# Forward product of the input stage in 64x64 tiles, and the output stage's 192 channels as 128 + 64

## The diff under test

Input stage: GpSimd makes the token sums of chunks 1, 3, 5, 6 and 7 of image 0 and all of image 1; VectorE those of chunks 0, 2 and 4. The forward product, whose constant is block diagonal (or block antidiagonal) in 64x64 blocks, leaves out the zero blocks: it is made of four products of 64x64, two for each half. Output stage: channels 0 to 127 of the inverse product go to 128 partitions; channels 128 to 191 of the chunk's first 256 tokens go to partitions 0 to 63 and those of the last 256 to partitions 64 to 127. VectorE copies 128x256 elements for 96x512. The projection works on each half chunk: a product over 128 rows, then one over 64 rows, on the upper or the lower half of the array. `w2` is laid out to fit, its last 64 rows twice.

```diff
+    ADDED_BY_DVE, ADDED_BY_POOL = [(0, 2, 4), (1, 3, 5, 6, 7) + tuple(range(NCH, 2 * NCH))]
...
-            for half in range(2):
-                sp.wait_ge(added[half], NCH // 2)
+            for half, chunks in enumerate((ADDED_BY_DVE, ADDED_BY_POOL)):
+                sp.wait_ge(added[half], sum(k < NCH for k in chunks))
                 stand_apart(sp, passed)
             sp.dma_start(xt, xv[0, 1]).then_inc(loaded[1], 16)
...
-               .then_inc(added[k % 2], 1)
+               .then_inc(added[k in ADDED_BY_POOL], 1)
...
-                if k % 2 == 1:
+                if k in ADDED_BY_POOL:
                     if k == 1:
                         pool.wait_ge(added[0], 1)
                     add_tokens(pool, nc.gpsimd, k)
...
-                if at and at[1] % 2 == 0:
+                if at and at[1] in ADDED_BY_DVE:
                     add_tokens(dve, nc.vector, at[1])
...
                     wait(pe, relued, c * 2 + 2)
+                    wait(pe, fcopied, c * 2)
+                    stand_apart(pe, passed)
                     for hf in range(2):
-                        wait(pe, fcopied, c * 2 - 1 + hf)
-                        stand_apart(pe, passed)
                         hidden = h0[:, k % 3, hf, :, :].rearrange("p a c -> p (a c)")
-
-                        mm(ps_f[:, hf, 0:2 * DI], f1[:, hf, :], hidden).then_inc(four, 1)
+                        for line in range(2):
+                            rows, to = slice(64 * line, 64 * line + 64), slice(64 * (line ^ hf), 64 * (line ^ hf) + 64)
+                            ins = mm(ps_f[to, hf, 0:2 * DI], f1[rows, hf, to], hidden[rows])
+                        ins.then_inc(four, 1)
...
-        ysb = sb("b3_y", [C, 2, 2, TC])
+        ysb = sb("b3_y", [128, 2, TC])
+        ysb_hi = sb("b3_y_hi", [128, 2, TC // 2])
...
-        ps_y = pb("b3_ps_y", [C, 2, TC])
-        ps_o = pb("b3_ps_o", [C, TC])
+        ps_yo = pb("b3_ps_yo", [128, 3, TC])
+        ps_y, ps_y_hi = ps_yo[:, 0, :], ps_yo[:, 1, 0:TC // 2]
+        ps_o = ps_yo[0:C, :, :].rearrange("c k n -> c (k n)")[:, 3 * TC // 2:5 * TC // 2]
...
-                    nc.scalar.activation(ysb[:, k % 2, 0, :], ps_y[:, 0, :], ACT.Copy).then_inc(y0, 1)
+                    nc.scalar.activation(ysb[:, k % 2, :], ps_y, ACT.Copy).then_inc(y0, 1)
...
-                    nc.vector.tensor_copy(ysb[:, k % 2, 1, :], ps_y[:, 1, :]).then_inc(y1, 1)
+                    nc.vector.tensor_copy(ysb_hi[:, k % 2, :], ps_y_hi).then_inc(y1, 1)
...
-                    for hf in range(2):
-                        for a in range(4):
-                            ins = mm(ps_y[:, hf, a * 128:(a + 1) * 128], dd[:, b, 4 * j + a, hf * C:(hf + 1) * C],
-                                     fi[:, :])
+                    for a in range(4):
+                        mm(ps_y[:, a * 128:(a + 1) * 128], dd[:, b, 4 * j + a, 0:128], fi[:, :])
+
+                    wait(pe, scaled, c)
+                    for a in (0, 2, 1, 3):
+                        to, cols = slice(64 * (a // 2), 64 * (a // 2) + 64), slice(128 * (a % 2), 128 * (a % 2) + 128)
+                        ins = mm(ps_y_hi[to, cols], dd[:, b, 4 * j + a, 128:DI], fi[:, :])
                     ins.then_inc(inversed, 1)
...
-                    wait(pe, scaled, c)
-                    mm(ps_o[:, :], w2[:, 0, :], ysb[:, k % 2, 0, :], True, False)
-                    mm(ps_o[:, :], w2[:, 1, :], ysb[:, k % 2, 1, :], False, True).then_inc(mixed, 1)
+                    sides = slice(0, TC // 2), slice(TC // 2, TC)
+                    for side in sides:
+                        mm(ps_o[:, side], w2[:, 0, :], ysb[:, k % 2, side], True, False)
+                    for n, side in enumerate(sides):
+                        rows = slice(64 * n, 64 * n + 64)
+                        ins = mm(ps_o[:, side], w2[rows, 1, :], ysb_hi[rows, k % 2, :], False, True)
+                    ins.then_inc(mixed, 1)
```

More of the change, by code:

```diff
@@ L1084, in spectrum_in_stage @@
         stored = [sem(f"b1_stored{b}") for b in range(2)]
-        added = [sem("b1_added_even"), sem("b1_added_odd")]
+        added = [sem("b1_added_dve"), sem("b1_added_pool")]
         centred, squared, logged, exped = sem("b1_centred"), sem("b1_squared"), sem("b1_logged"), sem("b1_exped")
@@ L1239, in step @@
                     c, k, r = at
-                    wait(pe, added[k % 2], c // 2 + 1)
+                    adder = k in ADDED_BY_POOL
+                    wait(pe, added[adder], (ADDED_BY_DVE, ADDED_BY_POOL)[adder].index(k) + 1)
                     wait(pe, squared, PAIRS * (c - 1))
@@ L1629, in step @@
                     wait(act, summed, c - 1)
-                    nc.scalar.activation(ob[:, k % 2, :], ps_o[:, :], ACT.Identity,
+                    nc.scalar.activation(ob[:, k % 2, :], ps_o, ACT.Identity,
                                          scale=bn[:, 0:1], bias=bn[:, 1:2]).then_inc(scaled, 1)
@@ L1804, in build @@
     last = {name: outer.enter_context(nc.sbuf_tensor(f"b3_{name}", shape, F32)) for name, shape in (
-        ("centre", [C, C]), ("average", [C, C]), ("idft1", [128, 128]), ("w2", [C, 2, C]), ("bn2", [C, 4]),
+        ("centre", [C, C]), ("average", [C, C]), ("idft1", [128, 128]), ("w2", [128, 2, C]), ("bn2", [C, 4]),
         ("wf1", [C, 4 * C]), ("wf2", [128, 3, C]), ("bf1", [128, 3]), ("bf2", [C, 1]))}
@@ L1942, in _weights @@
         w[n] = np.stack([v, v])[None]
-    w["w2"] = a["L1_attn_w2"].T.reshape(2, C, C)
+    t = a["L1_attn_w2"].T
+    w["w2"] = np.stack([t[:128], np.concatenate([t[128:], t[128:]])])
     w["bn2"] = np.stack([a["L1_attn_bn2_" + n] for n in ("gamma", "beta", "mean", "var")], 1)
```

## The program it belongs to

```python
t = _to_tokens(x)                       # x + layer 0; (b, 4096, 96)
h = relu(_bn1(_ln_t(t) @ w1.T))         # 192 channels
X = fft(h, axis=1, norm='ortho')        # over the 4096 tokens
xr = relu(X.real * rd - X.imag * idg + rb)
xi = relu(X.imag * rd + X.real * idg + ib)
y = ifft(xr + 1j * xi, axis=1, norm='ortho').real
t = t + _bn2(y @ w2.T)
t = t + _ffn(_ln_t(t))                  # 96 -> 384 -> 96, rounded to fp8 and fp16
```

## The kernel as it stood

| what | us |
|---|---|
| three runs | 1130.74, 1131.21, 1180.36 |
| profiled execution | 1128.16 (span 1126.3 of core 2; all cores 1116.1 to 1126.3) |
| mean granted TensorE clock of core 2 | 0.911 of full speed |
| windows 1030:1060, output stage | PE 30.00, DVE 22.80, ACT 24.64, POOL 6.76 busy of 30; clock 1.00 |
| windows 820:840 and 840:860, input stage | PE 18.48 and 15.71 busy of 20; clock 0.83 in both |
| input stage, starts of two centring products in the timeline | 853.94 and 857.42: 3.48 apart |
| sum of tokens on VectorE in image 1's chunks | 1.07 each |
| idle before the sums of image 1, ended by the load of x | VectorE 6.3, GpSimd 14.7 |

### One profiled run, no edit

How to read it: one execution, slowest core, us unless ns; L and a number is a source line. 1 busy time by engine, 2 the same in 40 slices (tenths; PEclk the granted TensorE clock), 3 DMA queues, 4 the chain that set the end, 5 groups by cost and what they waited for, 6 DMA issues and landing times. The chain is left out here.

```text
span 1126.3 us, 14306 instructions; the slowest of 8 cores (1116.1 to 1126.3 us)
## 1 busy us (share of the span) xinstructions
PE 901.4 (80%) x4496; PEld 326.4 (29%) x4496; DVE 893.8 (79%) x1161; ACT 717.3 (64%) x1360; POOL 702.5 (62%) x383
## 2 busy tenths in 40 slices
PE   1995888988987988889888896575688589769994
PEld 0331221221222222223122121010167444335551
DVE  4004999999989989999999999999957467626775
ACT  1365886786796786777778677444255337637884
POOL 2023797987888788788789789786732048701222
PEclk9998999999999999899899897586888889979996
DMA  9039698688788879869959859879266892385011
GB/s 245 5 82 218 168 237 214 157 231 202 187 211 203 189 187 222 200 167 230 222 137 248 206 137 245 210 165 222 64 190 207 195 225 72 126 175 91 1 57 56
DMA packets 81931, 191.71 MB, mean 170 GB/s; under 512 B 10288, under 2 KB 42032, under 8 KB 80544
## 3 DMA queue, kind: packets, MB, share of 16 engines
q1 hardware_dynamic: 78336, 175.62, 65.0%
q10 hardware_dynamic: 3520, 15.18, 3.7%
HBM read 155.31 MB, written 35.26 MB: 169 GB/s over the span
## 5 line engine op out<-in xcount | busy, mean ns | idle before, releaser
L935 DVE TENSOR_TENSOR_SCAN tokens<-da,hst,ps_x 128x512 f32<-128x512 f32 x384 | 468.5, 1261 | 0.2 <-POOL p L957 0.2
L769 ACT ACTIVATE da<-tokens,a_neg 128x512 f32<-128x512 f32 x384 | 254.7, 713 | 105.6 <-DVE tokens L935 56.5
L957 POOL TENSOR_TENSOR p<-tokens,early_bc 128x1024 f32<-128x1024 f32 x96 | 226.5, 2361 | 72.7 <-DVE tokens L935 67.6
L957 POOL TENSOR_TENSOR p<-tokens,c_odd 128x1024 f32<-128x1024 f32 x96 | 226.4, 2361 | 63.3 <-DVE tokens L935 57.4
L452 PE MATMUL ps_x<-dx_stack,xsel 128*128 128x512 bf16 x384 | 127.3, 418 | 102.9 <-DVE tokens L935 94.1
L927 DVE TENSOR_TENSOR ps_x<-ps_x,early_bc 128x512 f32<-128x512 f32 x192 | 122.3, 682 | 87.3 <-PE ps_x L452 87.3
L927 DVE TENSOR_TENSOR ps_x<-ps_x,b_odd 128x512 f32<-128x512 f32 x192 | 122.2, 681 | 12.6 <-PE ps_x L452 12.4
L452 PE MATMUL ps_y<-p,ysel 128*32 128x512 f32 x768 | 118.6, 689 | 1.7 <-POOL p L957 1.7
L452 PEld LDWEIGHTS ps_x<-dx_stack,xsel 128*128 128x128 bf16 x384 | 24.3, 99 | 245.9 <-DVE tokens L935 151.6
L452 PE MATMUL ps_pp<-early_delta,early_x 64*64 64x512 f32 (+1 forms) x756 | 91.4, 531 | 0.8 <-ACT early_delta L887 0.8
L1577 POOL TENSOR_TENSOR b_out<-b_t,b_o 96x512 f32<-96x512 f32 x16 | 23.3, 1456 | 101.1 <-DVE b_o L1714 93.8
(11 more groups left out here) (201 smaller groups left out, 1595.3 us busy)
## 6 DMA issues: line engine op xcount, KB each, us to landing
tokens<-dt_rows SPq DMA_DIRECT2D x192, 512.0 KB, 7.1
dx_rows<-dx_parts SPq DMA_DIRECT2D x24, 384.0 KB, 3.7
dx_stack<-dx_rows SPq DMA_DIRECT2D x72, 128.0 KB, 4.1
dt_rows<-dt SPq DMA_DIRECT2D x96, 64.0 KB, 7.4
b_at<-spectrum SPq DMA_DIRECT2D x6, 768.0 KB, 20.0
b_dd<-spectrum_back SPq DMA_DIRECT2D x12, 384.0 KB, 11.8
dft_fwd<-in_dft ACTq DMA_DIRECT2D x1, 4224.0 KB, 20.2
early_bc<-bc_rows SPq DMA_DIRECT2D x8, 512.0 KB, 8.2
```

Of the source, the lines that this page charges most:

```text
L769: ins = nc.scalar.activation(da[:, sv % NDA, j, :], dtb[:, sv % NDT, j, :], ACT.Exp, scale=a_neg[:, 2 * sv + j:2 * sv + j + 1])
L935: ins = nc.vector.tensor_tensor_scan(h[:, s % NH, j, :], decay[:, j, :], bu[:, j, :], hst[:, 2 * s + j:2 * s + j + 1], ALU.mult, ALU.add)
L957: return nc.gpsimd.tensor_tensor(out, a, b, op)
```

## A guess before measuring

TensorE was taken to bound the output stage, with ScalarE next. Output stage 12 us plus input stage net 3 us gained made 15 us together: 1116 us, range 1108 to 1125, with 0.86 for within 2%.

## Timing with the edit

New time over old: 0.9892, so faster.

The changed kernel takes 1119.12 us (median of four runs); against the kernel before, the ratio is 0.9892 (95% interval 0.9864 to 0.9921), about 12 us less of 1131. (Some runs of several kernels, up to 71 us longer with a die at a lower clock, are left out of all ratios here.) The profiled execution took 1119.53 us, its slowest core 1117.8 us against 1126.3.

What follows compares the result with a forecast made beforehand.

Steps and rivals of the forecast that it cites:

- Output stage, overlap of the pairs: Inverse product and projection: small passes in pairs of column or row tiles overlap, four of 128*64 taking 1.1 us.
- my 1.31: Inverse product in the output stage: 0.87 for the full half plus 0.44 for the 64-column one, down from 1.75 us.
- Output stage, 0.87 us saved a chunk: Output stage: inverse product at 1.31 and projection at 1.29 us together take 0.87 us less of TensorE a chunk.
- a way to the other side: Weight loads and tile-shape changes eat the pairs' overlap, earlier constant loads cost the input stage 3 us: 1134 us.
- Output stage, ScalarE as the next limit at 5.7 us: Output stage: ScalarE, busy 5.3 us a chunk and waiting for products in between, holds the period at 5.7, not 5.6.
- Output stage, 12 us in all: Output stage gain: 12 x 0.78 + 3 x 0.45 + 1.3 for the first, at the low clock, 12 us.
- Input stage, period 2.8 us: Input stage: forward product in four quarters about 0.64 us for 1.28, so TensorE needs 2.8 us a chunk for 3.48.
- Input stage, image 1 starts 3.5 us later: Input stage: image 1's load waits for GpSimd's fifth sum, comes 2.3 us later; its first product some 3.5 later.
- Input stage, the end: Tail of the input stage: the change returns about 1 us there.
- Input stage, the loss of VectorE's sum: Input stage: VectorE no longer makes image 1's first sum in 1.07 us, counted into its first product's later start.

## Looking back

### Why the prediction came out in total and failed in its parts

I forecast 1116 us, between 1108 and 1125; measured were 1119.12 us, 12 us less than before. Direction and range held, but by luck, as two wrong terms cancelled in part: I gave 12 us to the output stage and 3 to the input stage; they brought 2.4 and 7.6. **The main cause of the measured gain is a wait of VectorE for which my forecast had no term:** with nothing changed but the token sum of chunk 8, the first of image 1, moved to GpSimd, the input stage took 64.1 us instead of 70.5 and the kernel 0.9948 of its time; with all of the new division of the sums 63.9 us and 0.9938; with the four-tile forward product alone 70.5 us and 1.0003; with the output stage's change alone the kernel took 0.9973.

- **Output stage, overlap of the pairs: right.** Two 64-column products side by side cost half of two in a row. That 16 passes of the inverse product came down only from 1.75 to 1.48, not to my 1.31, isn't the passes: with the same ones in an order with two more changes of tile shape they took 1.82, so one change is 0.17, and 1.31 + 0.17 = 1.48.
- **Output stage, 0.87 us saved a chunk: this step failed.** I left out what it costs TensorE to go from full tiles to halves and back. Each change costs 0.17 us: two more a chunk made the period 6.61 instead of 6.27; two fewer, with 0.43 us of passes put back, made it 6.39 (6.27 - 0.34 + 0.43 = 6.36). The kernel has four a chunk, so 0.87 - 4 x 0.17 = 0.19, and 0.21 was measured. Half of the cost stands in the rows of products that didn't change, centring 0.86 to 1.03 and second layer 0.65 to 0.78. I had named loss of overlap by changes of shape as a way to the other side, and priced it at nothing in the sum. The Trainium skill says in "TensorEngine Tiling (Array Packing)", Key Properties, that changing the tiling mode, and not just the tile, drains the engine. The trace agrees: the first weight load behind the half tiles started 0.2 us after the start of the last passes ahead, where before it started with them.
- **Output stage, ScalarE as the next limit at 5.7 us: not reached.** TensorE's products fill all of the 6.27.
- **Output stage, 12 us in all: four to five times too much.** Steady chunks gave 0.21 each, the first four 0.23 or 0.24, and the start gave some 0.6 back.
- **Input stage, period 2.8 us: failed by the same term.** It came to 3.20 from 3.48. The forward product takes 0.80 us and not 0.64, and the centring product behind it 0.97 instead of 0.86: two changes a chunk, at the price found in the output stage 0.34 of the 0.65. In this stage that price was not tried by itself.
- **Input stage, image 1 starts 3.5 us later: wrong in size and in sign of what matters.** I let the load wait for five GpSimd sums of 2.28 us. But before, it waited for VectorE's sum of chunk 6, stuck in that engine's queue and begun only at 829.88 (core 0), when GpSimd's four had been over for 1.2 us; and GpSimd's fifth sum took 1.97 us, as VectorE made none beside it, and not 2.28. First token sum to first sum of image 1 is 24.9 us before and 24.8 after.
- **Input stage, the end: wrong in sign.** I counted about 1 us gained there. The new code lets the forward product wait for both copies of the chunk before, and with this code the last of them started 6.35 us for 5.68 after the fourth last (core 0, tiles alone).
- **Input stage, the loss of VectorE's sum: the missed mechanism.** I gave the 6.3 us of idle VectorE no price, and counted its sum of chunk 8 as help that the change takes away. It was what held the stage: for 6.6 us (core 0) nothing behind it in VectorE's queue was done, TensorE stood 4.4 us, and came back at a low clock, passes twice as long.
- **Why the tiles brought nothing alone and only 1.0 us (63.9 to 62.9) with the sums moved.** By 0.28 us a chunk they should give 4.5, less the 0.7 at the end. Alone, TensorE stood longer at the same stop (6.22 us for 4.42), with a second stretch of low clock later. With both, it catches up with other waits, and the clock falls behind one of them. On core 5 of the changed kernel it waits 0.65 us for image 1, then 2.11 us for ScalarE, which issues six loads of constants before the ReLU that the forward product needs, and is granted a clock of 0.66 from 852 to 857 us:

```profile
844.22 1.13 PE L1232 MATMUL b_ps_c<-early_bc,tokens 128*128 128x96 f32 x8 [0.65 <-POOL tokens L1140]
...
851.99 0.88 PE L1232 MATMUL b_ps_f<-b_h,early_bc 64*64 64x384 f32 x8 [2.11 <-ACT b_h L1223]
852.80 1.97 PE L1232 MATMUL b_ps_c<-early_bc,tokens 128*128 128x96 f32 x8
854.56 2.35 PE L1232 MATMUL b_ps_h<-early_bc,tokens 128*128 128x192 f32 x8
```

Cores 0 and 2 need only 61.4 us for this stage, and have full clock behind the same wait for ScalarE (1.88 us); the other six, granted 0.66 or 0.67 there, need 62.9 to 63.8. The kernels with the inverse product reordered and with the projection over all rows have this same input stage, and over all three kernels the parting is clean: 13 cores with full clock behind that wait need 61.3 to 61.8 us, 11 with 0.66 or 0.67 need 62.3 to 63.8. So with the sums moved the tiles are worth about 2.4 us where the clock holds, and the low clock takes back 1 to 2. What the loads cost was not tried by itself.

### What to carry to other kernels

An engine that does its list in order, and stands in front of an instruction for late data, holds all that lies behind it for other engines: ask of each such wait what is queued behind it, before you call the idle time free; one instruction moved to an engine with nothing urgent behind it was worth 6.4 us of stage time and, by the ratios, about half of this change. Count the passages between full and partial tiles, not only the passes: at 0.17 us each they took three quarters of what half tiles saved here, and part of the price shows up in the rows of the full products that follow. And a shorter stage saves only up to its next wait: the same tiles gave 0 to 2.4 us of a possible 4.5, depending on what stood ahead of them and on whether the clock fell behind a wait.

### What the runs showed of the hardware that I had not expected

- A passage between tile shapes costs TensorE 0.17 us at full clock, for 128x64 columns and for 64-row halves alike (period 6.27, 6.61 with two more, 6.39 with two fewer and 0.43 of passes more).
- Around a stop of 4.4 us (841.8 to 846.25, core 0 of the kernel before) TensorE was granted 0.50 of full speed, 1.2 GHz, from 844 to 850 us, and passes took twice their time (2.90 us for 1.45); around one of 6.2 us it was 0.50 from 844 to 850 too.
- After stops of 1.5 to 1.8 us in front of ScalarE, with the forward product on full tiles, the clock stayed full on 23 cores of 24 (the kernel before, the whole division of the sums alone, chunk 8 alone); the one other stop, 2.25 us, was followed by 0.77. After stops of 1.8 to 2.1 us with the product in four tiles it was 0.66 to 0.70 on 18 cores of 32 and full on 14, with no order by the length of the stop (1.82 us was followed by full clock on one core, 1.81 by 0.66 on another).
- GpSimd's 96x512 sum took 1.9 to 2.0 us by itself and 2.5 to 2.8 when it met a sum of VectorE; VectorE's took 1.02 to 1.04 by itself and 1.18 to 2.73 when it started while GpSimd's ran (core 0 of the kernel before).
